# Edge layers without attention: column numbers in PSUM, gathers written out with indices read in place

## The diff under test

- A tile of 128 column numbers is written to PSUM once at the start of each of the two edge stages (`iota_ps`), and the selects read it there instead of in SBUF.
- To make room for it the ring in PSUM has 3 groups in l2 instead of 4, and 7 instead of 8 in l3. The adds follow the selects by 2 and 6 groups instead of 3 and 7.
- The gathers take their indices from `src_sb` itself. The tiles `idx` and the copies to them are gone.
- The loops of POOL, DVE and PE over groups are written out, so that each of 208 groups has its own instructions.
- `same_destination` stands after the select of group 104 instead of behind the loop.

```diff
-        idx = [ph.sb(f"idx{i}", [P, SEG], I32) for i in range(4)]
...
+        iota_ps = ph.ps("iota_ps", 512)[:, 0:P]
...
-                gather_all(nc, pool, ph, sh, table, rows, idx, win_done, 1, idx_done, gathered)
+                for g in range(GROUPS):
+                    pool.wait_ge(win_done, g + 1)
+                    for t in range(GT):
+                        tile = g * GT + t
+                        nc.gpsimd.indirect_dma_start(
+                            out=rows[g % ROWS][:, t, :], out_offset=None, in_=table[:, :],
+                            in_offset=bass.IndirectOffsetOnAxis(ap=sh["src_sb"][:, tile:tile + 1].bitcast(U32), axis=0),
+                        ).then_inc(gathered[g % ROWS], 16)
...
-                def select(turn, b):
-                    g = turn * ROWS + b
+                def select(g):
                     dve.wait_ge(win_done, g + 1)
-                    select_group(nc, sel[b][:, :, :], sh, g).then_inc(sel_done, 1)
+                    col = sh["rel"][:, g * GT:(g + 1) * GT]
+                    nc.vector.tensor_tensor(sel[g % ROWS][:, :, :], iota_ps.unsqueeze(1).to_broadcast([P, GT, P]),
+                                            col.unsqueeze(2).to_broadcast([P, GT, P]), ALU.is_equal).then_inc(sel_done, 1)
...
-                for b in range(ROWS):
-                    select(0, b)
-                    if b == LAG - 1:
+                nc.vector.tensor_copy(iota_ps, sh["iota"][:, :]).then_inc(iota_in, 1)
+                dve.wait_ge(iota_in, 1)
+                for g in range(GROUPS):
+                    select(g)
+                    if g == LAG - 1:
                         if degree:
                             degrees()
                         if split:
                             bytes_of_sources()
-                    if b >= LAG:
-                        add(b - LAG, b - LAG)
-                with dve.Fori(1, GROUPS // ROWS) as turn:
-                    for b in range(ROWS):
-                        select(turn, b)
-                        add(turn * ROWS + (b - LAG), b - LAG + (ROWS if b < LAG else 0))
-                if split:
-                    same_destination()
+                    if split and g == GROUPS // 2:
+                        same_destination()
+                    if g >= LAG:
+                        add(g - LAG)
                 for g in range(GROUPS - LAG, GROUPS):
-                    add(g, g % ROWS)
+                    add(g)
...
-                with pe.Fori(0, GROUPS // ROWS) as turn:
-                    for b in range(ROWS):
-                        g = turn * ROWS + b
+                for g in range(GROUPS):
+                    b = g % ROWS
...
-                    edges_rows(nc, dram, sh, "l2", dram["tab2"], D, acc, 4, degree=(dinv_r, inv, last_edge, has, dinv_c))
+                    edges_rows(nc, dram, sh, "l2", dram["tab2"], D, acc, 3, degree=(dinv_r, inv, last_edge, has, dinv_c))
...
-                edges_rows(nc, dram, sh, "l3", dram["tab3"], H3, acc3, 8, split=(keep_on, one_dst, cont))
+                edges_rows(nc, dram, sh, "l3", dram["tab3"], H3, acc3, 7, split=(keep_on, one_dst, cont))
```

More of the change, by code:

```diff
@@ L1818, in edges_rows @@
         psa = ph.ps("psa", deep * GT * wide)
+        iota_ps = ph.ps("iota_ps", 512)[:, 0:P]
         S = ph.sem
         gathered = [S(f"gathered{i}") for i in range(ROWS)]
-        idx_done, sel_done = S("idx_done"), S("sel_done")
+        iota_in, sel_done = S("iota_in"), S("sel_done")
         win_done = S("win_done", ROWS)
@@ L1881, in _, with add @@
                 regs = [dve.alloc_register(f"{tag}_base{t}") for t in range(GT)]
-                def select(turn, b):
-                    g = turn * ROWS + b
+                def select(g):
                     dve.wait_ge(win_done, g + 1)
-                    select_group(nc, sel[b][:, :, :], sh, g).then_inc(sel_done, 1)
-                def add(g, b):
+                    col = sh["rel"][:, g * GT:(g + 1) * GT]
+                    nc.vector.tensor_tensor(sel[g % ROWS][:, :, :], iota_ps.unsqueeze(1).to_broadcast([P, GT, P]),
+                                            col.unsqueeze(2).to_broadcast([P, GT, P]), ALU.is_equal).then_inc(sel_done, 1)
+                def add(g):
                     bases = window_bases(dve, regs, sh, g)
@@ L1894, in add @@
                             a = acc[:, :, bass.ds(bases[t], P)]
-                            p = by_tile(b)[:, t, :].rearrange("p (k r) -> p k r", k=KH)
+                            p = by_tile(g)[:, t, :].rearrange("p (k r) -> p k r", k=KH)
                         else:
                             a = acc[:, bass.ds(bases[t], P)]
-                            p = by_tile(b)[0:rows_n, t, :]
+                            p = by_tile(g)[0:rows_n, t, :]
                         nc.vector.tensor_tensor(a, a, p, ALU.add).then_inc(added, 1)
@@ L1980, in _ @@
                     pe.wait_ge(ranked, 1)
-                with pe.Fori(0, GROUPS // ROWS) as turn:
-                    for b in range(ROWS):
-                        g = turn * ROWS + b
[L1984 to L1991, removed]
+                for g in range(GROUPS):
+                    b = g % ROWS
+                    pe.wait_ge(sel_done, g + 1)
+                    pe.wait_ge(gathered[b], g // ROWS * 64 + 64)
+                    pe.wait_ge(added, GT * (g + 1))
+                    for t in range(GT):
+                        for k, (f, n) in enumerate(blocks):
+                            last = nc.tensor.matmul(by_tile(g)[0:n, t, k * P:(k + 1) * P], rows[b][:, t, f:f + n], sel[b][:, t, :],
+                                                    start=True, stop=True)
+                    last.then_inc(win_done, 1)
 def nodes_mean(nc, dram, sh, acc, dinv_r, acc3, inv, dinv_c):
```

## What the kernel has to compute

```python
edge_index = jnp.stack([src, dst])
h = jnp.maximum(_layernorm(x, axis=-1), 0.0)
x = x + _L0_gnn_ref(h, ...)      # filters made from edge features, 256 wide
h = jnp.maximum(_layernorm(x, axis=-1), 0.0)
x = x + _L1_gnn_ref(h, ...)      # attention, 8 heads
h = jnp.maximum(_layernorm(x, axis=-1), 0.0)
x = x + _L2_gnn_ref(h, ...)
h = jnp.maximum(_layernorm(x, axis=-1), 0.0)
x = x + _L3_gnn_ref(h, ...)

# L2, the mean over the neighbours
h = x @ W + b
agg = jax.ops.segment_sum(h[col], row, num_segments=n)
return agg * inv_deg[:, None]

# L3, twice a convolution of this form (64 wide, then 2 wide), each with a batch norm
xw = x @ W
out = jax.ops.segment_sum(norm[:, None] * xw[s], d, num_segments=n)
```

## Where the time went without the edit

| | |
|---|---|
| median of the runs | 5895.27 us |
| profiled execution, span from first to last instruction | 5896.4 us |
| mean granted TensorE clock | 0.796 of full speed |
| PE / DVE / ACT / POOL busy | 71% / 64% / 26% / 61% of the span |
| gathers of L495 (layer 0, l2 and l3) | 2496, mean 1011 ns, 869.9 us idle before them |
| first and last gather of l2 | 3152.0 and 4216.4 us |
| first and last gather of l3 | 4361.3 and 5459.1 us |
| DMA | 92 GB/s of HBM traffic over the span |

### Its profile

How to read it: one execution, slowest core, us unless ns; L and a number is a source line. 1 busy time by engine, 2 the same in 40 slices (tenths; PEclk the granted TensorE clock), 3 DMA queues, 4 the chain that set the end, 5 groups by cost and what they waited for, 6 DMA issues and landing times. The chain is left out here.

```text
span 5896.4 us, 92206 instructions
## 1 busy us (share of the span) xinstructions
PE 4214.6 (71%) x24069; PEld 3471.9 (59%) x24069; DVE 3755.6 (64%) x8396; ACT 1533.3 (26%) x2511; POOL 3623.3 (61%) x3663
## 2 busy tenths in 40 slices
PE   5999999999968888888856655555553333333793
PEld 3888888887658888888845555555532223222231
DVE  4999999998558888888884444444453333333573
ACT  3766667665221111111132000000010000000571
POOL 1677777775047777777504777777437777777003
PEclk8999999999979888888877677777775555555796
DMA  5433333333334444444353333333331111111243
GB/s 167 123 104 103 104 103 103 106 102 90 103 100 109 110 104 105 101 103 106 75 154 101 103 101 102 102 102 102 114 82 25 25 25 25 25 25 25 69 113 104
DMA packets 417573, 537.47 MB, mean 91 GB/s; under 512 B 200349, under 2 KB 289577, under 8 KB 417353
## 3 DMA queue, kind: packets, MB, share of 16 engines
q0 software_dynamic: 154912, 381.74, 23.8%
q1 hardware_dynamic: 262442, 152.99, 9.8%
HBM read 482.43 MB, written 58.81 MB: 92 GB/s over the span
## 5 line engine op out<-in xcount | busy, mean ns | idle before, releaser
L495 POOL DMA_INDIRECT l_rows<-tmp_tab,l_idx x2496 | 2524.6, 1011 | 869.9 <-issue 727.2
L1989 PE MATMUL l_psa<-l_sel,l_rows 128*128 128x128 f32 (+1 forms) x4992 | 1026.3, 384 | 1130.5 <-DMA l_rows<-tmp_tab,l_idx 1043.5
L1989 PEld LDWEIGHTS l_psa<-l_sel,l_rows 128*128 128x128 f32 (+1 forms) x4992 | 897.8, 253 | 1259.4 <-issue 857.6
L1899 DVE TENSOR_TENSOR acc<-acc,l_psa 128x256 f32 (+1 forms) x1664 | 583.9, 351 | 1304.5 <-PE l_psa L1989 1123.8
L1159 POOL DMA_INDIRECT l_rows<-tmp_tab,l_idx x832 | 890.9, 1071 | 301.7 <-issue 219.4
L793 PE MATMUL l_psw<-l_fw,l_ssp 128*128 128x256 f32 x3328 | 763.0, 383 | 0.0
L793 PEld LDWEIGHTS l_psw<-l_fw,l_ssp 128*128 128x128 f32 x3328 | 616.7, 190 | 153.0 <-issue 77.2
L1473 PE MATMUL l_psa<-l_sel,l_rows 128*128 128x128 f32 x3328 | 598.3, 308 | 34.7 <-DVE acc L1361 26.6
L1361 DVE TENSOR_TENSOR acc<-acc,l_psa 128x384 f32 x832 | 460.8, 554 | 169.3 <-issue 67.9
L1473 PEld LDWEIGHTS l_psa<-l_sel,l_rows 128*128 128x128 f32 x3328 | 501.3, 216 | 60.8 <-DVE acc L1361 36.2
L512 DVE TENSOR_TENSOR l_sel<-iota,rel 128x512 f32<-128x512 f32 x624 | 426.2, 684 | 26.4 <-issue 13.9
(11 more groups left out here) (308 smaller groups left out, 5579.6 us busy)
## 6 DMA issues: line engine op xcount, KB each, us to landing
l_rows<-tmp_tab,l_idx POOLq DMA_INDIRECT x3328
l_edge<-in_edge_t SPq DMA_DIRECT2D x104, 256.0 KB
tmp_x<-n_X SPq DMA_DIRECT2D x39, 512.0 KB
n_X<-in_x SPq DMA_DIRECT2D x26, 512.0 KB
tmp_tab<-n_O POOLq DMA_DIRECT2D x26, 512.0 KB
l_win<-tmp_att_tab SPq DMA_DIRECT2D x832, 8.0 KB
n_X<-tmp_x SPq DMA_DIRECT2D x26, 512.0 KB
l_lo_b<-tmp_lo_row SPq DMA_DIRECT2D x52, 256.0 KB
```

Of the source, the lines that this page charges most:

```text
L495: nc.gpsimd.indirect_dma_start(out=rows[r][:, t, :], out_offset=None, in_=table[:, :], in_offset=bass.IndirectOffsetOnAxis(ap=idx[q][:, j: ...
L1899: nc.vector.tensor_tensor(a, a, p, ALU.add).then_inc(added, 1)
L1989: last = nc.tensor.matmul(by_tile(b)[0:n, t, k * P:(k + 1) * P], rows[b][:, t, f:f + n], sel[b][:, t, :], start=True, stop=True)
```

## Timing with the edit

Run time went down by 1.3%.

| | before | changed |
|---|---|---|
| median, same occasion | 5893.41 us | 5817.90 us |
| lowest and highest run | 5888.99 to 5900.13 | 5813.15 to 5824.13 |
| profiled span | 5896.4 us | 5818.2 us |
| first to last gather, l2 | 1064.4 us | 1041.0 us |
| first to last gather, l3 | 1097.8 us | 1040.6 us |

The ratio to before is 0.9867, with a 95% interval of 0.9855 to 0.9879. The change is faster by 75.5 us; 83 were forecast, to 5812, and the range of 5800 to 5838 holds the result.

A forecast was written before the change was run, and what follows sets the result against it. POOL's unbroken issue of gathers was taken to bound l2 and l3; −22 and −45 us of gather excess, −4 and −12 of copies, sum −83, gave 5812 us from 5895.3, range 5800 to 5838.

The forecast's parts named there:

- The bound, and the one to one: In l2 and l3 POOL issues gathers without pause; what a gather costs more or less goes one to one into time.
- iota, −67 us: Selects of l2 and l3 reading iota from PSUM stop holding gathers up: −22 us in l2, −45 in l3.
- the 2 us kept for the setup work: Part of l3's gather excess, put down to setup work before the first add and expected to stay: 2 us.
- Copies, −16 us: Dropping 52 index copies per layer from POOL's queue wins 4 us in l2 and 12 in l3.
- Straight code, 0: Writing out the loops in l2 and l3 wins nothing and exposes no code fetching: 0, at worst 31 us lost.
- Ring of 3, 0: PSUM ring of 3 groups in l2 (7 in l3), adds one group earlier: cost 0.
- the lockstep: Rival: in l2 matmuls, adds and select run one after another, 6.5 us per group, 312 us more, about 6124; 3%.
- The sum: All parts of the change in l2 and l3 together: −83 us, to 5812 us.
- a low side: Fast end of the forecast's own range, all of the excess and all of the copies won: 5803 us.
- PSUM doesn't free the gathers: Rival: selects delay gathers in l2 and l3 wherever iota lies; only the copies are won, −16, 5879 us; 5%.
- straight code stalls POOL: Rival: each code fetch shows in the gathers' pitch in l2 and l3; −52, 5843 us at worst; 6%.

The follow-up runs named there:

- Experiments 5 and 6: Changed kernel with each select of l2 and l3 issued twice, both reading iota from PSUM (5812.31 us, ratio 0.9851) or both from SBUF (5965.48 us, 1.0106).
- 7: Changed kernel with the operands' places exchanged, rel in PSUM and iota in SBUF, rings of 3 and 6 groups: 5814.06 us, ratio 0.9854.
- experiment 1: Kernel before with iota moved to PSUM, loops and index copies kept, rings of 2 and 4 groups: 5827.67 us, ratio 0.9879.
- experiment 2: Changed kernel with the selects reading iota in SBUF again, all else kept: 5873.70 us, ratio 0.9955.

## Looking back

### Why the prediction was right

By its own steps:

1. *The bound, and the one to one.* Right. First-to-last gather shrank by 80.6 us and the span by 78.2. The two ends forecast, 1039 and 1041 us, were 1041.0 and 1040.6.
2. *iota, −67 us.* Right in mechanism and size: 66.0 us of gather time, 20.1 in l2 where 22 were forecast and 45.9 in l3 where 45 were. Experiments 5 and 6 show that the operands' place is the cause, 7 that either one will do. One piece was mis-sized: the 2 us kept for the setup work went as well. The gather of the earlier trace rows, which started at 4371.07 and took 2.10 us, was not held by the setup work. It ended 0.83 us after this select, behind three memsets of which the first was running when it started:

```profile
4370.98 0.27 DVE L1912 MEMSET l_first_r<- 2x256 int32 x1
...
4371.73 0.61 DVE L512 TENSOR_TENSOR l_sel<-iota,rel 128x512 f32<-128x512 f32 x1
```

In experiment 1, with the same loops and memsets but iota in PSUM, a gather starts as far into the same memset and is not held:

```profile
4353.21 0.27 DVE L1916 MEMSET l_first_r<- 2x256 int32 x1
```

```profile
4353.30 0.95 POOL L495 DMA_INDIRECT l_rows<-tmp_tab,l_idx  x1 [0.30 <-issue]
```

So it is the select's operands here too, although this gather started 0.66 us ahead of the select; how a select can hold it from there isn't shown. In the changed kernel the moved comparison is left, 1.3 us instead of 1.7.
3. *Copies, −16 us.* Right in sum (16 us of gaps and copies), but wrong in what it consists of: 8.6 us are the copies' own place in the queue, and the rest was selects holding copies up. Taken one at a time, the two halves of the change give 72 us (iota) and 26 us (the rest), 98 together; both at once give 75 to 85. Part of the overlap is this half of the copies' price, which is won by either. Another part is the 9 us that gathers gain by the phase in experiment 2: once iota is in PSUM they are no longer there to be won.
4. *Straight code, 0.* Right. Code came in beside the gathers and the pitch stayed at 1.25 us; the queues in the changed l2, against one q8 row for the attention layer in the earlier trace rows:

```profile
q8 instruction: 27, 0.44, 0.2%
q14 instruction: 25, 0.20, 0.1%
```

5. *Ring of 3, 0.* Right. Only a ring of one sets the pace, and it costs what the lockstep was said to, 312 us forecast and some 335 measured between the variant's ratio and the changed kernel's.
6. *The sum.* 83 us forecast; 75.5 and 84.6 us measured on two occasions. Of the 9 us between these, 2.3 are the changed kernel's medians (its gather time differs by 3.8 us, 1576.8 and 1573.0) and 6.9 those of the kernel before, so how near either comes to 83 is in part luck. The interval of the first, 71 to 86 us, holds 83. One sum in the range was off: all of the excess and all of the copies are 72 + 18 = 90 us, a low side of 5805 and not 5803. Nothing hangs on it.

Of the rivals, "PSUM doesn't free the gathers" fell with the profile after, "straight code stalls POOL" with the 0.30 gaps. Of the two rules of the Trainium skill, "SBUF — State Buffer", section "Who interferes with whom", the runs bear out the one that two SBUF inputs contend with a GpSimd instruction that reads SBUF. The other, which the page infers, that tensor_tensor doesn't stall a DMA's descriptor generation, isn't so for a gather whose indices lie in SBUF: 982 ns on average beside selects with both inputs there, against 948.

### What to carry to other kernels

Where a stage is paced by gathers from POOL, look at the gathers' own durations: an excess over their floor (here 0.94 us) that lines up with DVE instructions of two SBUF operands is time on the path, however idle DVE is. Moving either operand to PSUM frees it, and the smaller ring in PSUM cost nothing here as long as two groups fit. Costs of such contention overlap and depend on phase, so each edit undone alone will not add up to the whole.

### What the runs showed of the hardware

- A gather is held by what DVE does near the gather's start. Before the change and in experiment 2, 431 gathers start inside a select from SBUF, over 0.05 us after its start and over 0.125 us before its end; 425 of them end 0.81 to 0.85 us after the select's end. Of 562 that start over 0.05 us ahead of such a select and are still under way when it starts, all but 3 take at most 0.98 us. Two of the three are the gather of the earlier trace rows and its like in experiment 2, both behind small memsets.
- With two such DVE instructions back to back a gather waits for both in l3 (100 of 105; the one of the timeline takes 1.64 us) and for the first alone in l2 (111 of 111). The excess is 60 us with one per group and 158 with two. Why the layers differ is not shown.
- Two operands in SBUF are not the only case. Once before the change, and in the same way in experiment 2 (1.35 us), a gather that starts 0.05 us into a bitwise operation on integers, whose one tensor operand is in SBUF, ends 0.82 us after that operation's end:

```profile
4364.43 1.35 POOL L495 DMA_INDIRECT l_rows<-tmp_tab,l_idx  x1 [0.30 <-issue]
```

```profile
4364.38 0.58 DVE L1904 TENSOR_SCALAR l_low<-l_runs 128x832 int32<-128x832 int32 x1
```

- A memset of 128x2048 integers doesn't hold a gather that starts inside it: 0.94 us before the change, at 4367.33, 4368.57 and 4369.82.
- A POOL copy of 128x16 integers suffers in the same way: 360 ns on average in l3 beside selects from SBUF, 205 over both layers beside selects from PSUM.
- A DVE comparison of 128x512 takes as long with one operand in PSUM (median 680 ns) as with both in SBUF (684 ns).
